# A four-layer graph network: operands of the tensor-product layer's VectorE products in PSUM, edges counted beside the first scatters, no drain of GpSimd and SyncE at phase ends

### Which function is being tuned?

```python
def reference(x, src, dst, edge_attr_4, edge_attr_8, edge_weight, node_vec, ...):
    x = layernorm(x + L0(x, src, dst, edge_weight, node_vec))
    x = layernorm(x + L1(x, edge_attr_8, edge_attr_4, src, dst))
    x = layernorm(x + L2(x, src, dst))
    return layernorm(x + L3(x, src, dst, edge_weight))

def L1(nodes, edge_attr, edge_sh, ...):         # 64 scalars and 64 vectors of 3 per node
    h = silu(edge_attr @ fc_w1 / sqrt(8))
    h = silu(h @ fc_w2 / sqrt(64))
    wA, wB, wC, wD = split(h @ fc_w3 / sqrt(64), 4)     # 64 each, per edge
    es, ev = ys[dst], yv[dst]                   # projected nodes, gathered per edge
    sh0, sh1 = edge_sh[:, :1], edge_sh[:, 1:]
    mid_s = concat([wA * es * sh0, wD * einsum('eud,ed->eu', ev, sh1) / sqrt(3)])
    mid_v = concat([wB * es * sh1, wC * ev * sh0])
    ns, nv = segment_sum(mid_s, src), segment_sum(mid_v, src)
    dn = rsqrt(maximum(segment_sum(ones, src), 1))      # the edges counted per node
    ...                                         # ns * dn, nv * dn, a projection, a norm
```

### Which lines change?

In layer 1 the weights that ScalarE writes (`wac`), one product of VectorE (`wb`) and a copy of the edges' directions (`sh_ps`, a new VectorE instruction per macro) lie in PSUM, so that each of the three products of 768 columns has one operand there. The narrow products that counted edges, and the addition of their sums, are gone; the edges are counted in the phase of the scatters by dst, on VectorE and TensorE, and the factors are made there, so the phase for them is gone. The sort by dst shares one phase with the scatters; loads and memsets ahead of layer 0 lie in that phase too, and layer 0 starts on the first part of its records. GpSimd and SyncE count up the phase semaphore without a drain, and GpSimd waits for its gathers instead.

```diff
             def load(e):
+                e.wait_ge(S("s_pos_d"), 1)
...
-        _, place, totals = sort("d")
-        phase(vector=place, tensor=totals)
+        def count_edges():
+
+            COLS = 8
+            s_oh = [S(f"s_deg_oh{h}") for h in range(2)]
+            s_used = [S(f"s_deg_used{h}") for h in range(2)]
+            s_nums, s_sum, s_go = S("s_deg_nums"), S("s_deg_sum"), S("s_deg_go")
+            s_max, s_root = S("s_deg_max"), S("s_deg_root")
+            nodes = room[:, 0:1024].bitcast(BF16).rearrange("p (h t n) -> p h t n", h=2, t=COLS)
+            bucks = room[:, 1024:1024 + COLS * NB].bitcast(BF16).rearrange("p (h t n) -> p h t n", h=2, t=COLS)
+            numbers, buckets = ps[:, 6, 0:P], ps[:, 6, P:P + NB]
+            total = ps[:, 7, 0:NB]
+            none = strip[:, NB:2 * NB]
+            rel = rels["s"]
+            turns = EC // (2 * COLS)
+
+            def vector(e):
+                e.sem_inc(s_go, 1)
+                e.wait_ge(s_nums, 1)
+                with e.Fori(0, turns) as i:
+                    for h in range(2):
+                        at = bass.ds(i * (2 * COLS) + h * COLS, COLS)
+                        e.wait_ge(s_used[h], i + 1)
+                        V.tensor_tensor(nodes[:, h], bcast(numbers, 1, [P, COLS, P]),
+                                        bcast(rel[:, at], 2, [P, COLS, P]), ALU.is_equal)
+                        V.tensor_tensor(bucks[:, h], bcast(buckets, 1, [P, COLS, NB]),
+                                        bcast(bkt[:, at], 2, [P, COLS, NB]), ALU.is_equal).then_inc(s_oh[h], 1)
+                e.wait_ge(s_sum, 1)
+                V.tensor_scalar(dn[:, :], total, 1.0, None, ALU.max).then_inc(s_max, 1)
+                e.wait_ge(s_root, 1)
+                c = vchain(e)
+                c(V.reciprocal(dn[:, :], dn[:, :]))
+                c.wait()
+
+            def tensor(e):
+                e.wait_ge(s_go, 1)
+                T.matmul(numbers, ident[:, :], iota[:, :], start=True, stop=True)
+                T.matmul(buckets, ident[:, :], iota26[:, :], start=True, stop=True).then_inc(s_nums, 1)
+                T.matmul(total, top(ident[:, :]), none, start=True, stop=False)
+                e.sem_inc(s_used[0], 1)
+                e.sem_inc(s_used[1], 1)
+                with e.Fori(0, turns) as i:
+                    for h in range(2):
+                        e.wait_ge(s_oh[h], i + 1)
+                        for t in range(COLS):
+                            last = T.matmul(total, nodes[:, h, t, :], bucks[:, h, t, :], start=False, stop=False)
+                        last.then_inc(s_used[h], 1)
+                T.matmul(total, top(ident[:, :]), none, start=False, stop=True).then_inc(s_sum, 1)
+
+            def scalar(e):
+                e.wait_ge(s_max, 1)
+                A.activation(dn[:, :], dn[:, :], ACT.Sqrt).then_inc(s_root, 1)
+
+            return dict(vector=vector, tensor=tensor, scalar=scalar)
...
+        _, place_d, totals_d = sort("d")
         fill_ring, scatter = write_by_dst()
         load, place, totals = sort("s")
         project0 = first_projection()
+        counted = count_edges()
...
+        def early_loads(e):
+            wt = io["L0_gnn_Wt"]
+            e.dma_start(rows[:, 0:8], row_bcast(wt[0])).then_inc(S("s_wt"), 16)
+            e.dma_start(rows[:, 8:16], row_bcast(wt[1])).then_inc(S("s_wt"), 16)
+            for q in range(Q):
+                e.dma_start(rows[:, 16 + q * H:16 + (q + 1) * H], row_bcast(io["L0_gnn_bt"])).then_inc(S("s_wt"), 16)
+            e.dma_start(deg[:, :], io["node_vec"]).then_inc(S("s_wt"), 16)
+
+        def sorted_records(e):
+            records = recs["d"].rearrange("(p t) w -> p t w", p=P)
+            for h in range(2):
+                e.wait_ge(S(f"s_put_d{h}"), 16 * RH * (EC // (2 * RH)))
+            e.dma_start(all_d[:, 0:FIRST, :], records[:, 0:FIRST, :]).then_inc(S("s_first_d"), 16)
+            e.dma_start(all_d[:, FIRST:, :], records[:, FIRST:, :]).then_inc(S("s_rest_d"), 16)
+
+        def prepare_first(e):
+            c = vchain(e)
+            tp = rows[:, 64:64 + 3 * NB // 2].bitcast(BF16).rearrange("p (j t) -> p j t", t=3)
+            left = small[:, 0:NB]
+            e.wait_ge(S("s_wt"), 16 * 7)
+            c(V.tensor_copy(tp[:, :, 0], deg[:, :]))
+            c.wait()
+            c(V.tensor_tensor(left, deg[:, :], tp[:, :, 0], ALU.subtract))
+            c.wait()
+            c(V.tensor_copy(tp[:, :, 1], left))
+            c.wait()
+            c(V.tensor_tensor(tp[:, :, 2], left, tp[:, :, 1], ALU.subtract))
+            c(V.memset(m_run[:, :, :], NEG))
+            c(V.tensor_copy(work[:, 2368:2432].bitcast(BF16), ident[:, :]))
+            c(V.memset(wts[:, :], 0.0))
+            e.wait_ge(S("s_ring_d"), (len(("source", "node", "time")) + 1) * (EC // RH))
+            c(V.memset(acc_raw[:, :, 0:AC], 0.0))
+            c.wait()
+
+        def row_bcast(src):
+            return src.partition_broadcast(P)
+
+        FIRST = 8 * Q
 
         def both(*fns):
             return lambda e: [fn(e) for fn in fns]
 
-        phase(sync=both(load, project0["sync"]), vector=both(place, project0["vector"]),
-              tensor=both(totals, project0["tensor"]), scalar=fill_ring, gpsimd=scatter)
+        phase(sync=both(load, project0["sync"], early_loads, sorted_records),
+              vector=both(place_d, place, project0["vector"], counted["vector"], prepare_first),
+              tensor=both(totals_d, totals, project0["tensor"], counted["tensor"]), scalar=both(fill_ring, counted["scalar"]), gpsimd=scatter)
...
+        def all_landed(e, totals):
+            for u, n in enumerate(totals):
+                if n:
+                    e.wait_ge(s_gather[u], n)
...
-                    e.dma_start(all_d[:, :, :].rearrange("p t w -> p (t w)"),
-                                recs["d"].rearrange("(p t) w -> p (t w)", p=P)).then_inc(S("s_wt"), 16)
-                    e.wait_ge(s_go, 1)
...
-                c(V.memset(acc, 0.0))
-                c(V.memset(m_run[:, :, :], NEG))
-                c(V.tensor_copy(identb, ident[:, :]))
-                if not timed:
-                    c(V.tensor_scalar(qz[:, :, :], qz[:, :, :], DH ** -0.5, None, ALU.mult))
-
-                for part in range(0 if timed else 2):
-                    c.wait()
-                    c(V.tensor_copy(qp[:, :, part * D:(part + 1) * D], qz[:, :, :]))
-                    c.wait()
-                    c(V.tensor_tensor(qz[:, :, :], qz[:, :, :], qp[:, :, part * D:(part + 1) * D], ALU.subtract))
-                if timed:
-                    e.sem_inc(S("c_nv"), 1)
-                    c(V.memset(wts[:, :], 0.0))
-                    e.wait_ge(S("s_wt"), 16 * 8)
-                    left = small[:, 0:NB]
-                    c(V.tensor_copy(tp[:, :, 0], deg[:, :]))
-                    c.wait()
-                    c(V.tensor_tensor(left, deg[:, :], tp[:, :, 0], ALU.subtract))
-                    c.wait()
-                    c(V.tensor_copy(tp[:, :, 1], left))
-                    c.wait()
-                    c(V.tensor_tensor(tp[:, :, 2], left, tp[:, :, 1], ALU.subtract))
-                else:
-                    c(V.tensor_scalar(bigI, ident[:, :], NEG, None, ALU.mult))
-                    for b in range(3):
-                        c(V.tensor_copy(sel[32 * b:32 * b + 32, :], ident[32 * b:32 * b + 32, 32 * b:32 * b + 32]))
-                c.wait()
-                e.sem_inc(s_go, 1)
...
-            wac = work[:, 1536:2048].rearrange("p (q a n) -> p q a n", q=Q, a=2)
-            wb = work[:, 2048:2304].rearrange("p (q n) -> p q n", q=Q)
+            wac = ps[:, 7, :].rearrange("p (q a n) -> p q a n", q=Q, a=2)
+            wb = ps[:, 2, 256:512].rearrange("p (q n) -> p q n", q=Q)
+            sh_ps = [ps[:, 2, 128 + 16 * v:128 + 16 * v + 12].rearrange("p (q d) -> p q d", q=Q) for v in range(2)]
...
-                T.matmul(psDeg[m.v], top(oh[:, m.u, q, :]), top(ones[:, 0:1]), start=(q == 0), stop=(q == Q - 1))
...
+            def keep_directions(e, m):
+                V.tensor_copy(sh_ps[m.v], r_sb[:, m.u, :, 3:6]).then_inc(s["sh"], 1)
+
             def messages(c, e, m, nxt):
 
                 y = rows_y[m.u]
                 yv = y[:, :, MUL:4 * MUL].rearrange("p q (d n) -> p q d n", d=3)
-                shd = r_sb[:, m.u, :, 3:6]
-                shb = bcast(shd, 3, [P, Q, 3, MUL])
+                shb = bcast(sh_ps[m.v], 3, [P, Q, 3, MUL])
+                shc = bcast(r_sb[:, m.u, :, 3:6], 3, [P, Q, 3, MUL])
                 o = msg[m.v]
                 e.wait_ge(s_gather[m.u], m.turns(64) + gathered[m.u])
+                e.wait_ge(s["sh"], m.done())
                 k = c(V.tensor_tensor(g3, yv, shb, ALU.mult))
                 one_hot(e, nxt, 0)
                 one_hot(e, nxt, 1)
@@ -1897,6 +1968,7 @@
                 c.wait(k)
                 k_dot = c(V.tensor_tensor(dot, dot, g3[:, :, 2, :], ALU.add))
                 one_hot(e, nxt, 3)
```

(48 more changed lines are left out.)

### What did one profiled run look like?

How to read it: one execution, slowest core, us unless ns; L and a number is a source line. 1 busy time by engine, 2 the same in 40 slices (tenths; PEclk the granted TensorE clock), 3 DMA queues, 4 the chain that set the end, 5 groups by cost and what they waited for, 6 DMA issues and landing times. The chain is left out here.

```text
span 8572.3 us, 121939 instructions
## 1 busy us (share of the span) xinstructions
PE 6026.2 (70%) x27004; PEld 3701.9 (43%) x27227; DVE 5581.4 (65%) x14495; ACT 2410.9 (28%) x7255; POOL 6041.9 (70%) x5564
## 2 busy tenths in 40 slices
PE   5100057777777777599999976999999997555554
PEld 2000034444444444344444444666666664334433
DVE  7000056666666667488888868999999997222223
ACT  0000034344444444133333322444444443000000
POOL 4777767777777777488888863666666664777772
PEclk8555567776767777799999998999999998777776
DMA  2000033333333334133323352444444444333344
GB/s 87 18 1 1 1 94 105 107 105 107 105 107 105 107 108 108 45 85 84 85 84 84 85 55 90 126 125 126 126 126 124 124 126 97 103 105 105 104 100 47
DMA packets 405936, 777.60 MB, mean 91 GB/s; under 512 B 196002, under 2 KB 225420, under 8 KB 405260
## 3 DMA queue, kind: packets, MB, share of 16 engines
q0 software_dynamic: 279488, 712.60, 32.3%
q1 hardware_dynamic: 126412, 64.60, 2.6%
HBM read 736.75 MB, written 40.07 MB: 91 GB/s over the span
## 5 line engine op out<-in xcount | busy, mean ns | idle before, releaser
L1793 POOL DMA_INDIRECT gat<-y,rec_sb_s x892 | 1197.4, 1342 | 272.9 <-issue 248.3
L913 POOL DMA_INDIRECT gat<-kv,rec_sb_d x896 | 965.8, 1078 | 297.1 <-issue 271.2
L1356 POOL DMA_INDIRECT gat<-kv,rec_sb_s x900 | 861.3, 957 | 396.8 <-issue 312.2
L2057 POOL DMA_INDIRECT gat<-x,rec_sb_d x892 | 848.1, 951 | 323.6 <-issue 260.9
L1551 DVE TENSOR_REDUCE small<-ps 128x2 f32<-128x1024 f32 x884 | 1041.2, 1217 | 1.6 <-PE ps L1419 1.5
L494 POOL DMA_INDIRECT rec_s<-wts,rows x784 | 848.0, 1082 | 238.9 <-issue 238.0
L2071 PE MATMUL ps<-gat,oh 128*128 128x256 f32 x1760 | 649.2, 535 | 520.4 <-DMA gat<-x,rec_sb_d 401.0
L433 POOL DMA_INDIRECT rec_d<-small x784 | 765.2, 976 | 337.3 <-issue 246.6
L1834 PE MATMUL ps<-big,oh 128*128 128x512 f32 x1760 | 943.5, 635 | 0.0
L995 PE MATMUL ps<-big,oh 128*128 128x264 f32 x1768 | 789.6, 563 | 0.3
L945 PE MATMUL ps<-qz,work 128*128 x1792 | 680.0, 545 | 142.1 <-issue 128.9
(11 more groups left out here) (275 smaller groups left out, 13570.0 us busy)
## 6 DMA issues: line engine op xcount, KB each, us to landing
gat<-kv,rec_sb_s POOLq DMA_INDIRECT x900, 3.6
gat<-kv,rec_sb_d POOLq DMA_INDIRECT x896, 3.8
rec_sb_s<-rec_s SPq DMA_DIRECT2D x448, 32.0 KB, 2.2
gat<-y,rec_sb_s POOLq DMA_INDIRECT x892, 2.8
gat<-x,rec_sb_d POOLq DMA_INDIRECT x892, 2.8
kv<-big SPq DMA_DIRECT2D x52, 256.0 KB, 2.0
rec_d<-small POOLq DMA_INDIRECT x784
rec_s<-wts,rows POOLq DMA_INDIRECT x784
```

What stands on the lines that cost most here:

```text
L913: e.indirect_dma_start(out=gat[:, m.u, q, :], out_offset=None, in_=table, in_offset=bass.IndirectOffsetOnAxis(ap=r_sb[:, m.u, q, 0:1].bitc ...
L1356: e.indirect_dma_start(out=gat[:, m.u, q, :], out_offset=None, in_=table, in_offset=bass.IndirectOffsetOnAxis(ap=r_sb[:, m.u, q, 0:1].bitc ...
L1793: e.indirect_dma_start(out=rows_y[m.u][:, q, :], out_offset=None, in_=y1, in_offset=bass.IndirectOffsetOnAxis(ap=r_sb[:, m.u, q, 0:1].bitc ...
L2057: e.indirect_dma_start(out=gat[:, m.u, q, 0:D], out_offset=None, in_=x3, in_offset=bass.IndirectOffsetOnAxis(ap=r_sb[:, m.u, q, 0:1].bitca ...
```

### How long did it take before?

| what | value |
|---|---|
| median of 3 runs | 8575.47 us (8574.01 to 8577.38) |
| profiled execution, its own time | 8574.13 us |
| span of its profile | 8572.3 us |
| busy: PE, DVE, POOL, ACT | 70%, 65%, 70%, 28% |
| granted TensorE clock, mean | 0.813 of full speed |
| scatters by dst (POOL, line 433) | 784, 976 ns each |
| gathers of layer 1 (POOL, line 1793) | 892, 1342 ns each |

### What did the forecast say?

Three engines ran nearly level in layer 1's loop; TensorE would then set about 6.2 us per macro. Layer 1's 82 us plus phase ends of 6, 12 and 15 us gave about 115 to 120: 8455 us, within 8385 to 8515.

### Did it help?

Run time went down by 0.98%.

| | kernel before | changed kernel |
|---|---|---|
| median | 8574.74 us (8569.61 to 8581.88, 6 runs) | 8490.48 us (8487.27 to 8495.46, 6 runs) |
| ratio to before, 95% interval | | 0.9902 (0.9889 to 0.9915) |
| span of the profile | 8572.3 us | 8496.3 us |
| granted TensorE clock, mean | 0.813 | 0.813 |

The changed kernel is faster by 84 us in the medians and by 76 us between the two profiled executions, which the following accounts for.

What follows compares the result with a forecast made beforehand.

Steps and rivals of the forecast that it cites:

- The ends of phases: At phase ends: first scatter at least 6 us sooner, layer 0's first gather perhaps 12 us, factor phase and drains some 15.
- TensorE sets layer 1's turn: Layer 1's loop: counting products cost TensorE 0.35 us per macro; without them it sets about 6.2 us, worth 82 us.
- The slow gathers come from VectorE's products with both operands in SBUF: Layer 1: gathers take 1346 ns against 0.98 us outside; one operand in PSUM brings GpSimd's turn to 5.1 to 5.9 us.
- that curing them shortens the loop here: Layer 1's loop: GpSimd, occupied 6.5 of 6.59 us, runs nearly level with TensorE, so its load should fall too.
- VectorE's long products did not slow: Layer 1: a VectorE product of 256 columns takes 419 ns with an operand in PSUM and 418 without.
- The counting hides beneath the scatters: Phase of the scatters by dst: the counting itself hides beneath the scatters, where VectorE is idle.
- The forecast's way to a slower kernel: 98 pairs of counting products delay scatters about 1.6 us each, 155 us; layer 1 gains nothing; about 8695 us; slower 0.03.
- The earlier start of the scatters: Before the scatters by dst: the first scatter no longer waits for at least 6 us of bucket search.
- The gap ahead of layer 0: Between scatters and layer 0: its first gather starts perhaps 12 us sooner, out of a gap of 24 us.
- The factor phase and the drains: Over some twenty phase ends: the factor phase and the drains are worth some 15 us more.

### Why was the prediction right, and which of its steps were not?

**Main cause.** The kernel gained 84 us (8574.74 to 8490.48 us) for two reasons. First, the products that counted edges left TensorE's queue in layer 1: with the work of counting put back there, and all else as changed, layer 1's loop took 1463 us instead of 1416, and the ratio to the kernel before went from 0.990 to 0.996. Second, the scatters by dst start 13 us earlier, and layer 0's first gather follows the last scatter after 4.2 us instead of 24.3. The first reason is shown by that run. The second is read from the traces before and after: no run undid the merged phases alone, nor the phase of the factors, and where the 7 us come from by which the loop with the counting put back is shorter than before (1463 against 1470 us) is not shown.

**The direction and the range: right.** Forecast were 8455 us, within 8385 to 8515, and a gain of 115 to 120 us; the measured gain is 84. The term that was too high is layer 1's, put at 82 us and measured at 54.5. The ends of phases, put at some 33 us, gave 21.5 between the two profiled executions, and some 30 by the medians (84 less 54.5).

**TensorE sets layer 1's turn: right in the engine, wrong in the size.** The forecast took 0.35 us per macro off TensorE for the four counting products of a macro and came to a turn of 6.2 us and a gain of 82 us (0.35 off 6.59 is 6.24; the 82 us are 0.37 over 223 macros). TensorE's busy time did fall by 0.35 us per macro (6.41 to 6.06), but the turn fell by 0.23 only, to 6.36 us, and the loop became 54.5 us shorter. What the forecast left out is that TensorE's turn also holds a wait. Before the first layer of the edge network it waits for ScalarE to copy the transposed records, and ScalarE first finishes four weight activations of the macro before, some 1.1 us. That wait stood in the trace before, at 0.18 us per macro, and is 0.29 after. One macro of TensorE before the change, from the transposition (line 1802) to the first layer (line 1808),

```profile
4205.11 0.30 PE L1802 MATMUL ps<-ident,rec_sb_s 128*64 128x128 f32 x1
4205.24 0.17 PE L1833 MATMUL ps<-ones,oh 128*128 128x1 bf16 x1
4205.27 1.10 PE L1834 MATMUL ps<-big,oh 128*128 128x512 f32 x2
4206.56 0.71 PE L1808 MATMUL ps<-work,rows 64*128 64x128 f32 x4 [0.18 <-ACT work L1862]
```

and after it:

```profile
4203.23 0.30 PE L1870 MATMUL ps<-ident,rec_sb_s 128*64 128x128 f32 x1
4203.37 1.02 PE L1901 MATMUL ps<-big,oh 128*128 128x512 f32 x2
4204.68 0.71 PE L1876 MATMUL ps<-work,rows 64*128 64x128 f32 x4 [0.29 <-ACT work L1929]
```

One of the four counting products (line 1833) stood in this stretch. The stretch takes 1.45 us in both, because ScalarE sets its end, so taking that product out only made the wait longer. With the work of counting put back it is 1.45 us too. With ScalarE's copy moved ahead of the activations the wait went to zero, the stretch to 1.09 us, the turn to 5.99 us, and the kernel to 0.981 of the kernel before. So 6.36 us was not the time of TensorE's products; it was those and a dependence.

**The slow gathers come from VectorE's products with both operands in SBUF: right; that curing them shortens the loop here: wrong.** One operand in PSUM brought a gather from 1346 to 961 ns, and putting the operands back brought 1285 ns. But the loop took 1417 us with them back and 1416 us without, and the ratio was 0.9905 against 0.9902. GpSimd's four gathers and their gaps fell further than forecast, to 4.9 us per macro instead of 5.1 to 5.9, and VectorE's long products did not slow (952 ns against 954), as forecast. The forecast had read GpSimd, occupied for 6.5 us of a turn of 6.59, as level with TensorE. The trace before already said that it was not the limit: VectorE, which takes the gathered rows, had one kind of wait in 1100 us from the middle of the loop, 120 us for TensorE's sums, and none for a gather; over the whole loop its waits for gathers came to 17 us, near the loop's two ends. With the operands in SBUF again GpSimd was occupied for 1095 of 1100 us in a turn of 6.36 us, and VectorE still never waited for a gather there. It becomes the limit once TensorE's wait is gone: with ScalarE's order turned, operands in SBUF gave a loop of 1486 us, with VectorE waiting 149 of every 1100 us for gathers, and operands in PSUM 1338 us.

**The counting hides beneath the scatters: right.** In the changed kernel's trace the 98 pairs of products run between 245 and 384 us. The groups are the two products, and the scatters between 260 and 400 us, a stretch in which most of the pairs fall:

```profile
L612 DVE TENSOR_TENSOR gat<-ps,by_src 128x1024 bf16<-128x1024 f32 x98 | 119.0, 1214 | 0.5 <-PE ps L626 0.5
L614 DVE TENSOR_TENSOR gat<-ps,acc 128x208 bf16<-128x208 f32 x98 | 35.7, 364 | 0.0
...
L435 POOL DMA_INDIRECT rec_d<-small x109 | 105.5, 968 | 34.6 <-issue 34.6
```

The scatters between 260 and 400 us before, where VectorE was idle:

```profile
L433 POOL DMA_INDIRECT rec_d<-small x109 | 105.6, 969 | 34.6 <-issue 34.6
```

VectorE spends 155 us on the counting, each product with one operand in PSUM, and a scatter takes 968 ns beside it and 969 without. The forecast's way to a slower kernel, scatters held back by 155 us, did not come about.

**The ends of phases: the parts were off, the sum less so.** The earlier start of the scatters was put at 6 us and gave 13.0: the bucket search that they no longer wait for is two VectorE instructions of 6.26 us each, and the forecast went by one. Of the 13.0 us 4.9 went back while the scatters overlap the rest of that sort, 3.3 of them in the first scatter, which takes 4.4 us instead of 1.2 beside a VectorE product with both operands in SBUF. The gap ahead of layer 0 was put at 12 us and gave 20.1. With the drains put back it is 11.6 us, so 12.7 us came from the work that was moved out of it, as forecast, and 7.4 from the drains. The factor phase and the drains were put at 15 us. Without the drains the kernel stood at 0.9901 of the kernel before and with them put back at 0.9926; these intervals overlap, but by the idle times in the two traces the drains are worth 22 us net, the 7.4 among them. What the phase of the factors was worth was not measured. Everything behind layer 0's first gather, layer 1's loop aside, took 6.7 us more in the profiled execution after the change than in the one before. No cause was found for it. Another profiled execution of the changed kernel took 26.7 us less over the same stretches, so the 6.7 us lie within what executions differ by, and this pair can't show the gain of the drains there.

The Trainium skill, on the page "SBUF — State Buffer", section "Who interferes with whom", says that a VectorE instruction with two inputs in SBUF contends with a GpSimd instruction that reads SBUF, and that one with at most one input there, outside VectorE's 2-port modes, does not. Taking GpSimd's gathers and scatters for such instructions, the gathers (1346 ns with two, 961 ns with one) and the scatters beside the counting (968 ns) agree.

### What carries over to other kernels?

An engine without idle time is not yet the limit: ask who waits for it, and take the engine that the waits lead to, here TensorE, and behind it a ScalarE copy that stood in the wrong place of its queue. Work taken out of a stretch whose end another engine sets gives nothing there: of four counting products, the one in such a stretch only made the wait longer (0.18 to 0.29 us). A change that makes a second engine faster may measure as nothing and still be needed for the next step: the PSUM operands gave nothing while TensorE had its wait for ScalarE, and 149 us once that wait was gone. Work that an engine can do in an idle stage, in a form that leaves its neighbours alone, costs nothing there: 155 us of counting on VectorE hid beneath the scatters.

### What did the runs show of the hardware?

A gather that GpSimd issues while VectorE multiplies two long operands from SBUF takes nearly as much longer as it runs beside those products. In the timeline before, one that starts with the first of two such products:

```profile
5001.05 0.96 DVE L1906 TENSOR_TENSOR big<-work,gat 128x768 f32<-128x768 f32 x1
5001.07 2.63 POOL L1793 DMA_INDIRECT gat<-y,rec_sb_s  x1 [0.30 <-issue]
...
5001.91 0.96 DVE L1909 TENSOR_TENSOR big<-work,rec_sb_s 128x768 f32<-128x768 f32 x1
```

It takes 2.63 us, while a gather beside other work takes 0.95 us; the two products run for 1.80 us after its start. The first scatter by dst after the change, which starts at 83.48 us and takes 4.42 us, met the same, beside a VectorE product of two SBUF operands that lie on a single partition:

```profile
80.60 6.26 DVE L371 TENSOR_TENSOR gat<-oh,small 1x5876 f32<-1x5876 f32 x1
86.89 6.26 DVE L374 TENSOR_REDUCE oh<-gat 1x226 f32<-1x5876 f32 x1
```

It ends 1.04 us after that product, and the four scatters beside the reduction, which reads one operand, take 0.96 to 0.98 us each. How much of this a loop pays depends on where the gathers fall: with both operands in SBUF the mean was 1346, 1285 and 1358 ns at turns of 6.59, 6.36 and 6.65 us, so the stall of one run can't be carried to another.

ScalarE's weight activations took 368 ns each into SBUF and 341 ns into PSUM. The Trainium skill's page "ScalarE: Activation LUTs", section "Step-by-step: what each stage is for", calls PSUM the lower-latency destination for ScalarE, and this pair agrees.

With the drains of GpSimd and SyncE put back, GpSimd's idle time was 5.0 to 7.4 us longer at each of the five ends of a phase of gathers or scatters (the 5.0 us behind layer 1 are uncertain, as that idle time was 9.1 to 13.8 us in six traces without drains). The end of the program, from GpSimd's last copy on, was longer without them: 76.2 to 76.6 us in six traces, against 69.2 and 69.6 us in the two with drains; why was not tried.
